# Five middle blocks instead of three, and a sixth output block, turned by VectorE squares and GpSimd copies

### What does this kernel compute?

```python
def reference(x, adj, L0_gnn_evals, L0_gnn_t):        # x 4096x128, adj 4096x4096, float32
    t_eff = jnp.clip(t[0], 1e-08, None)
    x_spec = jnp.einsum('nk,nc->kc', adj, x)           # first pass
    coefs = jnp.exp(-evals * t_eff)[:, None]
    out = jnp.einsum('nk,kc->nc', adj, coefs * x_spec) # second pass
    return _layernorm(x + out, axis=-1)                # eps 1e-5
```

### What was edited?

Blocks 1 to 5 of the first pass and output blocks 0 to 5 go the moved way (before, 3 to 5 and 0 to 4). So TensorE turns blocks 0, 6 and 7 and output block 6 in whole, where it turned blocks 0, 1, 2, 6, 7 and output blocks 5 and 6. Squares are taken ahead of units 50, 53, 56, 59 and 62 (before 50, 52 and 54), and used ahead of units 58, 61, 64, 67 and 70 (before 58, 62 and 66). The squares wait in two places of `x_raw`, each reused by the block two later once that one's copies have landed; the copies land in four places, two of them in `rows`, with a semaphore each. The second pass takes its eight parts in the order 0, 1, 2, 6, 3, 7, 4, 5, with the rows of the matrix laid out on the host to match.

```diff
-MOVED = 5
-EARLY = range(3, 6)
+MOVED = 6
+EARLY = range(1, 6)
+K_ORDER = [0, 1, 2, 6, 3, 7, 4, 5]
...
-        spectra_landed = [sem(f"spectra_landed{i}") for i in range(2)]
+        spectra_landed = [sem(f"spectra_landed{i}") for i in range(T)]
...
         def early_squares(b):
 
-            return x_raw[:, (MOVED + b - EARLY.start) * W:(MOVED + b - EARLY.start + 1) * W]
-
-        def early_landed(b, m):
-
-            return landed[:, b % 2].rearrange("p (q m c) -> p m q c", m=T, c=Q)[:, m]
+            at = MOVED + (b - EARLY.start) % (BLOCKS - MOVED)
+            return x_raw[:, at * W:(at + 1) * W]
+
+        def early_landed(b):
+
+            i = (b - EARLY.start) % T
+            return landed[:, i] if i < 2 else rows[:, i - 2].rearrange("p m c -> p (m c)")
+
+        def early_tile(b, m):
+
+            return early_landed(b).rearrange("p (q m c) -> p m q c", m=T, c=Q)[:, m]
+
+        def spectra_copies(b):
+
+            return 16 * T * T * ((b - EARLY.start) // T + 1)
 
         def squares_due(u):
 
-            return [b for b in EARLY if HEAD + 2 + 2 * (b - EARLY.start) == u]
+            return [b for b in EARLY if HEAD + 2 + 3 * (b - EARLY.start) == u]
 
         def early_due(u):
 
-            return [b for b in EARLY if HEAD + 10 + 4 * (b - EARLY.start) == u]
+            return [b for b in EARLY if HEAD + 10 + 3 * (b - EARLY.start) == u]
...
+            store(BLOCKS - 3)
             store(BLOCKS - 2)
...
-                act.wait_ge(spectra_landed[b % 2], 16 * T * T * ((b - EARLY.start) // 2 + 1))
+                act.wait_ge(spectra_landed[(b - EARLY.start) % T], spectra_copies(b))
...
                 pool.wait_ge(spectra_ready, b - EARLY.start + 1)
-                if b >= EARLY.start + 2:
-                    pool.wait_ge(moved_lo_ready, b - EARLY.start - 1)
+                if b >= EARLY.start + T:
+                    pool.wait_ge(moved_lo_ready, b - EARLY.start - T + 1)
...
                 dve.wait_ge(x_lo_ready, len(X_ENDS) - 1)
+                if b >= EARLY.start + BLOCKS - MOVED:
+                    sent = b - BLOCKS + MOVED
+                    dve.wait_ge(spectra_landed[(sent - EARLY.start) % T], spectra_copies(sent))
                 nc.vector.transpose(early_squares(b), ps_acc[:, b]).then_inc(spectra_ready, 1)
...
-                dve.wait_ge(turned, turns(BLOCKS - 1) + 1)
+                dve.wait_ge(moved_added, MOVED)
...
-                u, k = UNITS - 1, TILES - T + i
+                u, k = UNITS - 1, K_ORDER[-1] * T + i
...
-                acc, k = ps_acc[:, bank(u // PER_BLOCK)], u % PER_BLOCK * T + i
-                return (acc, k, x_hi, x_lo) if u < PHASE else (acc, k, y_hi, y_lo)
+                acc, q = ps_acc[:, bank(u // PER_BLOCK)], u % PER_BLOCK
+                at = q * T + i
+                return (acc, at, at, x_hi, x_lo) if u < PHASE else (acc, K_ORDER[q] * T + i, at, y_hi, y_lo)
...
-                if b == BLOCKS and q in EARLY:
-                    pe.wait_ge(moved_lo_ready, q - EARLY.start + 1)
+                if b == BLOCKS and K_ORDER[q] in EARLY:
+                    pe.wait_ge(moved_lo_ready, K_ORDER[q] - EARLY.start + 1)
                 elif b == BLOCKS:
-                    pe.wait_ge(y_lo_ready, turns(q))
+                    pe.wait_ge(y_lo_ready, turns(K_ORDER[q]))
```

More of the change, by code:

```diff
@@ L340, in round_moved_y @@
                     y = nc.scalar.activation(y_hi[:, k * C:(k + 1) * C].rearrange("p (q c) -> p q c", c=Q),
-                                             early_landed(b, m), ACT.Copy, scale=coef[:, k:k + 1])
+                                             early_tile(b, m), ACT.Copy, scale=coef[:, k:k + 1])
                 y.then_inc(moved_hi_ready, 1)
@@ L434, in move_spectra @@
                 pool.wait_ge(spectra_ready, b - EARLY.start + 1)
-                if b >= EARLY.start + 2:
-                    pool.wait_ge(moved_lo_ready, b - EARLY.start - 1)
+                if b >= EARLY.start + T:
+                    pool.wait_ge(moved_lo_ready, b - EARLY.start - T + 1)
                 for a in range(T):
                     for q in range(T):
-                        nc.gpsimd.dma_start(landed[a * Q:(a + 1) * Q, b % 2, q * C:(q + 1) * C],
-                                            early_squares(b)[q * Q:(q + 1) * Q, a * C:(a + 1) * C]).then_inc(spectra_landed[b % 2], 16)
+                        nc.gpsimd.dma_start(early_landed(b)[a * Q:(a + 1) * Q, q * C:(q + 1) * C],
+                                            early_squares(b)[q * Q:(q + 1) * Q, a * C:(a + 1) * C])\
+                            .then_inc(spectra_landed[(b - EARLY.start) % T], 16)
             for b in EARLY:
@@ L487, in low_moved_y @@
                     y = nc.vector.scalar_tensor_tensor(out=y_lo[:, tile].rearrange("p (q c) -> p q c", c=Q),
-                                                       in0=early_landed(b, m), scalar=coef[:, k:k + 1],
+                                                       in0=early_tile(b, m), scalar=coef[:, k:k + 1],
                                                        in1=y_hi[:, tile].bitcast(F32).rearrange("p (q c) -> p q c", c=Q),
@@ L755, in hi_products @@
                 for i in range(span(u, h).start // W, span(u, h).stop // W):
-                    acc, k, side_hi, side_lo = operands(u, i)
+                    acc, k, at, side_hi, side_lo = operands(u, i)
                     tile, part = slice(k * C, (k + 1) * C), a_hi[:, u % SPLIT, i * W:(i + 1) * W]
-                    nc.tensor.matmul(acc, side_hi[:, tile], part, start=k == 0, stop=False)
+                    nc.tensor.matmul(acc, side_hi[:, tile], part, start=at == 0, stop=False)
                     if u < HEAD and i == 0:
@@ L767, in lo_products @@
                 for i in range(span(u, h).start // W, span(u, h).stop // W):
-                    acc, k, side_hi, _ = operands(u, i)
+                    acc, k, at, side_hi, _ = operands(u, i)
                     mm = nc.tensor.matmul(acc, side_hi[:, k * C:(k + 1) * C], a_lo[:, u % SPLIT, i * W:(i + 1) * W],
-                                          start=False, stop=k == TILES - 1 or u == UNITS - 2 and i == T - 1)
+                                          start=False, stop=at == TILES - 1 or u == UNITS - 2 and i == T - 1)
                 if h == steps(u) - 1:
@@ L777, in operands @@
                     k, b = head(u, i)
-                    return ps_acc[:, b], k, x_hi, x_lo
-                acc, k = ps_acc[:, bank(u // PER_BLOCK)], u % PER_BLOCK * T + i
-                return (acc, k, x_hi, x_lo) if u < PHASE else (acc, k, y_hi, y_lo)
+                    return ps_acc[:, b], k, k, x_hi, x_lo
+                acc, q = ps_acc[:, bank(u // PER_BLOCK)], u % PER_BLOCK
+                at = q * T + i
+                return (acc, at, at, x_hi, x_lo) if u < PHASE else (acc, K_ORDER[q] * T + i, at, y_hi, y_lo)
             def unit(u):
@@ L841 @@
         "a_cols": np.ascontiguousarray(tiles(adj)[HEAD:]),
-        "a_rows": tiles(adj.T[order_k][:, order]),
+        "a_rows": tiles(adj.T[order_k.reshape(BLOCKS, W)[K_ORDER].ravel()][:, order]),
         "evals": np.ascontiguousarray(evals[order_k].reshape(N // P, P).T),
```

### What did one profiled run look like?

How to read it: one execution, slowest core, us unless ns; L and a number is a source line. 1 busy time by engine, 2 the same in 40 slices (tenths; PEclk the granted TensorE clock), 3 DMA queues, 4 the chain that set the end, 5 groups by cost and what they waited for, 6 DMA issues and landing times.

```text
span 366.8 us, 4464 instructions
## 1 busy us (share of the span) xinstructions
PE 359.8 (98%) x1596; PEld 294.9 (80%) x1596; DVE 329.8 (90%) x318; ACT 276.7 (75%) x247; POOL 63.4 (17%) x134
## 2 busy tenths in 40 slices
PE   8899999999999999999999999999999999999995
PEld 6787788878888888888888888888888888888884
DVE  4898899899889987999989988999898998999994
ACT  5886778788687777897887776886967868688741
POOL 0000000000000005927000170703408062000000
PEclk9999999999999999999999999999999999999998
DMA  7999999999999999999999999999999999999910
GB/s 255 415 411 407 425 416 411 422 422 421 419 422 420 424 419 416 375 384 394 385 422 398 416 392 402 395 394 420 382 416 396 399 412 378 425 423 422 412 47 29
DMA packets 27445, 141.60 MB, mean 386 GB/s; under 512 B 4896, under 2 KB 7584, under 8 KB 12576
## 3 DMA queue, kind: packets, MB, share of 16 engines
q1 hardware_dynamic: 23184, 139.16, 94.0%
q0 software_dynamic: 4096, 2.11, 2.2%
q10 hardware_dynamic: 144, 0.07, 0.1%
HBM read 137.12 MB, written 2.10 MB: 380 GB/s over the span
## 4 chain that ended last, share of the span: by engine, by line
PE 90%; DMA 6%; SPq 1%; DVE 1%; ACT 1%; issue 0%; ACTq 0%
PE ps_acc L758 30%; PE ps_acc L769 30%; PE ps_acc L761 29%; DMA raw<-in_a_wide 6%; SPq L286 1%; PE ps_turn L712 1%; PE ps_acc L719 1%; ACT a_hi L315 1%; DVE a_lo L460 0%; DVE stat L566 0%; SPq L254 0%; DVE mean_var L613 0%; DVE sums L561 0%; ACT rows L382 0%; DVE centred L633 0%
## 5 line engine op out<-in xcount | busy, mean ns | idle before, releaser
L460 DVE TENSOR_TENSOR a_lo<-raw,a_hi 128x2048 fp32r<-128x2048 f32 (+2 forms) x168 | 292.7, 1778 | 27.3 <-ACT a_hi L315 25.6
L315 ACT ACTIVATE a_hi<-raw 128x2048 fp32r<-128x2048 f32 (+2 forms) x168 | 248.8, 1507 | 57.0 <-DMA raw<-in_a_wide 27.9
L758 PE MATMUL ps_acc<-a_hi,x_hi 128*128 128x512 f32 x256 | 101.3, 396 | 1.7 <-ACT a_hi L315 1.6
L761 PE MATMUL ps_acc<-a_hi,x_lo 128*128 128x512 f32 x256 | 100.0, 391 | 0.0
L758 PE MATMUL ps_acc<-a_hi,y_hi 128*128 128x512 f32 x252 | 98.3, 390 | 0.0
L761 PE MATMUL ps_acc<-a_hi,y_lo 128*128 128x512 f32 x252 | 98.1, 389 | 0.0
L769 PE MATMUL ps_acc<-a_lo,x_hi 128*128 128x512 f32 x256 | 70.2, 391 | 0.0
L769 PE MATMUL ps_acc<-a_lo,y_hi 128*128 128x512 f32 x252 | 67.5, 390 | 0.0
L758 PEld LDWEIGHTS ps_acc<-a_hi,x_hi 128*128 128x128 f32 x256 | 48.2, 188 | 14.8 <-ACT a_hi L315 3.3
L769 PEld LDWEIGHTS ps_acc<-a_lo,x_hi 128*128 128x128 f32 x256 | 47.8, 188 | 10.8 <-DVE a_lo L460 1.0
L761 PEld LDWEIGHTS ps_acc<-a_hi,x_lo 128*128 128x128 f32 x256 | 48.2, 188 | 9.8 <-DVE x_lo L452 0.3
(11 more groups left out here) (51 smaller groups left out, 74.1 us busy)
## 6 DMA issues: line engine op xcount, KB each, us to landing
raw<-in_a_rows SPq DMA_DIRECT2D x64, 1024.0 KB, 9.2
raw<-in_a_wide SPq DMA_DIRECT2D x36, 1024.0 KB, 12.3
raw<-in_a_cols SPq DMA_DIRECT2D x16, 1024.0 KB, 10.1
raw<-in_a_wide SPq DMA_DIRECT2D x22, 512.0 KB, 12.4
out<-rows SPq DMA_DIRECT2D x7, 256.0 KB, 9.2
landed<-sums POOLq DMA_DIRECT2D x80, 16.0 KB, 6.1
raw<-in_a_wide SPq DMA_DIRECT2D x4, 256.0 KB, 3.6
x_raw<-in_x SPq DMA_DIRECT2D x2, 512.0 KB, 12.8
```

Source lines behind the costliest of these rows:

```text
L315: nc.scalar.activation(a_hi[:, u % SPLIT, span(u, h)], raw[:, u % RAW, span(u, h)], ACT.Copy)\
L460: nc.vector.tensor_tensor(a_lo[:, u % SPLIT, span(u, h)], raw[:, u % RAW, span(u, h)], a_hi[:, u % SPLIT, span(u, h)].bitcast(F32), ALU.su ...
L758: nc.tensor.matmul(acc, side_hi[:, tile], part, start=k == 0, stop=False)
L761: mm = nc.tensor.matmul(acc, side_lo[:, tile], part, start=False, stop=False)
```

### What were the times without the change?

| | |
|---|---|
| median of 3 runs | 369.41 us |
| time of the profiled execution | 368.91 us |
| its span | 366.8 us |
| TensorE busy | 359.8 us, 98% of the span |
| VectorE busy | 329.8 us, 90% |
| ScalarE busy | 276.7 us, 75% |
| GpSimd busy | 63.4 us, 17% |
| data moved by DMA | 141.60 MB, mean 386 GB/s |
| granted TensorE clock | 0.996 |

### What was predicted before the run?

TensorE, busy 98% of the span, was taken to bound both passes; three turns fewer at 0.48 us give 369.4 - 1.4 = 368.0 us, taken as 368.1 for small losses, range 367.6 to 369.5.

### Faster or slower?

Change in run time: +0.44%.

The changed kernel takes 371.40 us (median of 7 runs) where the kernel before takes 369.62 us beside it: a ratio of 1.0044, 95% interval 1.0028 to 1.0061. It is slower, by about 1.6 us in the ratio and 1.8 us in the medians. The two profiled executions lie a little farther apart, 371.37 against 368.91 us.

What follows compares the result with a forecast made beforehand.

Steps and rivals of the forecast that it cites:

- The gain from TensorE: Both passes: three of seven whole turns go, two in the first pass, at 0.48 us each, 1.4 us in all.
- That the added work lies beside the path: Added squares (0.71 us a block) and copies stay off the path if VectorE keeps its lead; at most a microsecond.
- the third square: First pass: it needs the first block's sixteen copies, landed around 157, and stands near 158 to 160; VectorE's lead covers it.
- That the late cluster fits once more: Second pass: blocks 5 and 6 finish together as 4 and 5 did, VectorE about half a microsecond ahead there.
- The way to the other side: Copies land late behind full load queues and TensorE runs dry beyond the gain: about 370.4 us; slower, chance 0.10.
- the sign of danger: First pass: VectorE waits two or three microseconds at the third, fourth or fifth square for late copies.

### Why was the prediction wrong?

Forecast were 368.1 us, within 367.6 to 369.5, and a gain with chance 0.72; measured were 371.4 us, 0.44% slower than before.

**The gain from TensorE: right.** The forecast took 0.48 us for each of three turns, 1.4 us in all. TensorE did stand 0.97 us ahead at unit 54, behind the two turns that the first pass lost, and gained 0.48 us more at the third, at units 112 and 113. With all small copies cut to a quarter of their bytes, and all else of the change kept, the kernel took 367.66 us, ratio 0.9952 (0.9937 to 0.9967); part of that comes from copies that the kernel before has too.

**That the added work lies beside the path: the step that failed.** The forecast counted the added copies as time of GpSimd (0.5 us each) and as a latency (7 us), and in its sum asked only whether the third square would wait. That one did not wait: the first set landed at 157.3 us, against a forecast of 157, and the square was taken at 158.3. What was left out is that the copies share the 16 DMA engines with the loads of the matrix, and that these engines had only 8% to spare (0.23 us of each 2.72). That is the main cause of the slowdown: the kernel before with 48 idle copies added, and nothing else touched, took 372.64 us against 369.47, ratio 1.0075 (1.0049 to 1.0101). That is 2.8 us of cost against 1.4 us of gain, 1.4 us in all, where the change cost 1.6. It works in two ways.

- *The copies queue up behind each other.* GpSimd issues a set of 16 in 8.0 us, but beside the loads a set landed only each 10.1 to 11.4 us. Three sets with a pause, as before, hide this; five in a row do not. The last copy of a set landed 7.2 us behind its issue for the first set and 12.0 us for the fifth. So VectorE waited 2.1 and 1.0 us at the fourth and fifth square, ScalarE 3.0 us for the fifth block, and TensorE lost 2.1 us by unit 71. With quarter copies in both passes the last copy of the fourth set still landed 10.3 us behind its issue (12.2 us with full ones), so the bytes are not all of this; the waits went, since each set came 0.9 to 4.0 us earlier. The squares' waits are only where it first shows: with a place for each of the five the kernel took 372.13 us (ratio 1.0061, 1.0041 to 1.0081).
- *The loads lose their lead.* Without copies (units 38 to 52) a 1 MB unit landed each 2.49 us, which is 0.23 us less than the 2.72 us in which TensorE uses it. Beside the copies, from unit 53 to 71, it took 2.97 us (199.76 less 146.36, over 18): 8.6 us more than 18 x 2.49 for five sets, 1.7 us a set. (In the kernel before the same 18 units took 5.3 us more for three sets, and 7.5 us more with idle copies beside them, so 1.5 to 1.8 us a set.) The loads' own 8 KB packets took 344 ns each in that stretch (147 to 187 us) and 312 before it (110 to 140 us). The lead that is lost comes back by only 0.23 us a unit. A load landed 4.65 us ahead of ScalarE's use of it at unit 78 in the kernel before, and 2.49 us after the change; the copies of the output blocks then used that up, the time from landing to use was 0.02 us from unit 95 to 98 (before, 0.13 to 0.63 us, though 0.02 us there too from unit 111 to 114), and VectorE's bursts of work for an output block, which a lead had covered, reached TensorE. That the copies bring this about is shown by the run with quarter copies in both passes, where that time stayed above 0.7 us and the losses at units 108 and 123 went.

The Trainium skill says in "DMA: Bandwidth & Descriptors", section "Queues, rings and completion order", that each DMA engine goes round its queues packet by packet. The trace agrees as far as it goes: load packets grew from 312 to 344 ns beside copies of another queue. In what order an engine took them no run here shows.

A copy's packets of 1,024 bytes took 49 ns and a load's of 8,192 bytes 314 ns (medians of the kernel before), so by the byte the small packet costs 25% more. A cut to a quarter of the bytes, with half as many packets of data and half as much in each, halved the queue's share of the engines (2.9% to 1.4%) and removed the loss.

**That the late cluster fits once more: wrong in size.** The forecast carried VectorE's lead where output blocks 4 and 5 end together, half a microsecond by its reckoning, over to blocks 5 and 6. There was no such margin: in the kernel before that cluster already delayed TensorE by 0.19 us, and the changed kernel lost 1.2 us at units 123 and 124. With output block 5 alone changed, 0.7 us were lost there against 0.5 to 0.7 us gained, and the kernel took 369.18 us, ratio 0.9989 (0.9966 to 1.0011). With quarter copies in both passes, and so with early loads, 0.33 us of the loss was left.

**The way to the other side.** The forecast named late copies and VectorE waiting at the third to fifth square, with 370.4 us and a chance of 0.10. The fourth and fifth square did wait, 3.1 us together, so the sign of danger was read rightly and priced too low. The price was taken from the waits alone, and the units behind 72, where 1.8 of the 4.0 us of loss arose, were not in it.

What stays open: whether a set costs by its bytes, by the number of its packets of data or by their time, since the cut to a quarter lowered all three; why the sets of two such runs landed at a different pace (one each 9.2 to 10.3 us, and 6.4 to 10.6 us); and why the profiled executions differ by up to 1.1 us ahead of unit 48.

### What carries over to other kernels?

When a change moves work from a full engine to "free" copies, price the copies against the DMA engines too: compare the pace at which loads land when nothing else runs (2.49 us here) with the pace at which they are used (2.72 us), and see how much of that margin each set of copies takes (1.7 us here, seven or eight units' worth of recovery). A busiest engine at 98% does not show that it is the only bound; a row of loads that land just as they are needed, as in the second pass here, is a second one waiting behind it. To see what added traffic costs before making the change, add it to the kernel as it is, with results that nobody reads.

### What did the hardware show that was not expected?

- Small copies from GpSimd beside a full stream of loads land at a rate of their own: with a place for each of the five blocks, a set of 16 copies of 16 KB each 10.3 to 11.4 us, slower than their 8.0 us of issue, with the latency of the last growing from 7.3 to 13.7 us over five sets.
- Such a set delays the loads by 1.7 us (1.5 to 1.8 in three kernels), although its own share of the 16 engines comes to 1.0 us (2.2% of 366.8 us for 128 copies, times 16); the rest shows as longer load packets, 344 instead of 312 ns.
- Cutting the copies' bytes to a quarter brought the median landing from 9.0 to 5.4 us and in a second run to 5.8, with as many copies and as many packets, of which half as many carried data; the slowest still took 8.4 us in the one and 10.8 in the other (12.7 with full copies).
